# Moving the next batch's x transposes and Q projection ahead by two units in the early batches of a cross-attention and mixture-of-experts layer

## The chip, the cores and the metric

The kernel runs on one core of one Trainium2 chip, in one launch. The metric is the device time of a run in microseconds. The kernel before took 378.15 us (median of 3 runs, 377.25 to 378.17).

## What is computed

One layer on x of shape (8, 256, 256): eight batches of 256 tokens, each token a row of 256. Cross-attention with 16 heads of 16 runs against a context of 77 rows per batch, then a feed-forward part with a shared expert and 16 routed experts, one of them per token. Everything is float32. Cut to what matters:

```
qh, kh, vh = proj(layernorm(x), Wq, bq), proj(ctx, Wk, bk), proj(ctx, Wv, bv)
scores = einsum('bhqd,bhkd->bhqk', qh, kh) * HD ** -0.5
scores = where(mask == 0, -1e9, scores)
out = einsum('bhqk,bhkd->bhqd', softmax(scores), vh)
x = x + out @ Wo.T + bo
y = layernorm(x)
shared = silu(y @ w_gate.T) * (y @ w_up.T) @ w_down.T
x = x + shared + sum over experts of (sigmoid(score) * y through the top expert)
```

## The kernel before

**Stages.** Up to some 190 us the attention runs, batch after batch. Then come the router, the shared expert for the last three batches, and the routed experts in 20 steps of gathered rows. From the fourth batch on (`EARLY = 3`, the flag `shared` in the code) each attention batch also carries the shared expert's matmuls for the batch three before it (`early`). Batches 0 to 2 don't have them; they are the early batches that the change is about. They are written out one by one by `batches` (`n` is 0, 1, 2); the batches in the middle are a hardware loop, and the last is again written out.

**A batch.** It has 8 units `k` (half of the heads of one channel block for 128 queries), taken in four pairs `j`. For a pair TensorE makes the scores (`score_pair`, L629), VectorE takes the mask's minimum out of PSUM (L1193) and the maximum (L1200), ScalarE takes the exponentials unit by unit (`exponential`, L994, four instructions each), VectorE sums and inverts (L1204, L1208), GpSimd divides (`normalise`, L491). TensorE transposes the probabilities (`transpose_prob`, L643), two blocks for an even unit and three for an odd one, four units behind; ScalarE copies them out of PSUM (`read_probT`, L1003); TensorE multiplies them with the values (`attend_pair`, L659), eight units behind; ScalarE copies the result (`read_attT`, L988) and TensorE projects it (`project_out`, L672).

**What the next batch needs.** During a batch, keys and values of the next one are made on TensorE (`project_k`, L587; `project_v`, L594) and read by VectorE (`read_kv`, L1169 and L1173); SP then spreads the values over a block matrix with twelve small copies (`place_values`, L320), on which the first `attend_pair` of that batch waits. The normalised x of the next batch is transposed (`transpose_xn`, L603), copied by ScalarE (`read_xnT`, L975), multiplied with Wq (`project_q`, L614) and read with its bias by ScalarE (`read_q`, L980). The first `score_pair` of the next batch stands at unit 7 and waits for that read.

**What sets the order.** Every engine runs its own list in order, and the lists are written out by hand: the `batch` functions of the five engines say which call stands at which unit `k`. Engines meet through semaphores alone. In the order of TensorE, unit `k` holds `attend_pair` (even units), `transpose_prob`, and behind odd units `score_pair` for the next pair, after which there is a gap into which one of the moved pieces is put. Two waits matter for the change: `transpose_prob(k)` waits until the copy of unit `k-2` has left its PSUM bank, and `project_q` waits both for `read_xnT` and for the values to have been read, since they share a bank:

```
if bank != bank_o:
    pe.wait_ge(val_ready, b + 1)
pe.wait_ge(xnT_out, b + 1)
```

In ScalarE's list of an early batch, `ahead` puts the probability copies of units 0, 2 and 4 before the exponentials of that unit:

```
ahead = not shared and k in (0, 2, 4)
```

Of the kernel before, what the change touches and what calls it, by code (L numbers as in the profile page):

```python
# [32 lines left out]
def xattn_moe(nc, x, ctxT, mask, wqkvoT, qkbias, vobias, wrT, wguT, wdT, wexp, out):  # L33
    B, S, D = x.shape
# [31 lines left out]
    with ctx:  # L66
# [206 lines left out]
        def unit_at(q, s, k):  # L273

            if k >= 0:
                return q, s, k
            return (q, 0, k + UB) if s else (q - 1, 1, k + UB)
# [304 lines left out]
        def _(pe):  # L582
# [15 lines left out]
            def transpose_xn(q, s):  # L598
                b = 2 * q + s
                pe.wait_ge(xn_ready, 2 * (b + 1))  # L600
                for c in range(DC):
                    for t in range(QT):
                        mm = pe.transpose(ps[:, bank_m[1], c * S + t * P:c * S + (t + 1) * P],  # L603
                                          xn[:, t, c * P:(c + 1) * P], ident[:, :])
                mm.then_inc(xnT_psum, 1)
# [116 lines left out]
            def batch(q, s, n):  # L722

                b = 2 * q + s
                nq, ns = (q + 1, 0) if s else (q, 1)
                pq, pp = (q, 0) if s else (q - 1, 1)
                last = n == B - 1
                shared = n is None or n >= EARLY
                for k in range(UB):
                    if k == 6 and shared and not last:  # L730
                        pe.wait_ge(early_h, FC * (2 * q + (s - EARLY)) + 3)
                        project_q(nq, ns, bank_m[0])
                    if k % 2 == 0 and n != 0:
                        attend_pair(*unit_at(q, s, k - V_LAG), n != 1)
                    if k == 1 and shared:
                        early_transpose(2 * q + (s - EARLY), 1 - s)
                    if k == 7 and shared:
                        early_down_tile(1 - s, 1)
                    if k >= T_LAG or n != 0:
                        transpose_prob(*unit_at(q, s, k - T_LAG), n != 0 or k >= T_LAG + 2)  # L740
                    if k % 2 == 1 and k < UB - 1:
                        score_pair(q, s, k + 1, True)
                    elif k == UB - 1 and not last:
                        score_pair(nq, ns, 0, True)
                    if k == 3 and shared:
                        early(q, s, 3, last)
                    if k == 3 and not shared:
                        if n not in (0, 1):
                            pe.wait_ge(x1_added, b - 1)
                        transpose_xn(nq, ns)  # L750
                    if k == 5 and not shared:
                        project_q(nq, ns, bank_m[0])
                    if k == (0 if shared else 1) and not last:
                        pe.wait_ge(ctx_ready[ns], 16 * (nq + 1))
                        pe.wait_ge(q_out, DC * (b + 1))
                        project_k(ns)
                        project_v(ns, bank_m[0], 2 * K)
                    if k == 2 and not last and shared:
                        if n not in (0, 1):
                            pe.wait_ge(x1_added, b - 1)  # L760
                        transpose_xn(nq, ns)
                    if k == 7 and n != 0:
                        project_out(pq, pp, last)
                    if k not in (3, 7) and shared:
                        early(q, s, k, last)
                    if k == 0 and n == EARLY - 1:
                        pe.wait_ge(w_ffn_in, 48)
# [196 lines left out]
            last = NSTEP - 1  # L964
# [7 lines left out]
        def _(act):  # L972
# [4 lines left out]
            def read_q(q, s, bank):  # L977
                act.wait_ge(q_psum, 2 * q + (s + 1))
                for c in range(DC):
                    act.activation(qT[s][:, c, :], ps[:, bank, c * S:(c + 1) * S], ACT.Identity,  # L980
                                   bias=bq_scaled[:, c:c + 1], scale=SCALE).then_inc(q_out, 1)
# [8 lines left out]
            def exponential(q, s, k):  # L990
                j, at = k // 2, k % 2 * HU
                act.wait_ge(s_top, UB // 2 * (2 * q + s) + (j + 1))
                for h in range(at, at + HU):
                    ins = act.activation(prob[j][:, h, :], prob[j][:, h, :], ACT.Exp, bias=negtop[j][:, h:h + 1])  # L994
                ins.then_inc(exp_done, 1)

            def read_probT(q, s, k, started):
                b = 2 * q + s
                act.wait_ge(pt_psum, UB * b + (k + 1))
                if started:  # L1000
                    act.wait_ge(pv_done, UB // 2 * (b - 1) + (k // 2 + 1))
                lo, hi = (2, NCH) if k % 2 else (0, 2)
                act.activation(probT[k // 2][:, lo:hi, :].rearrange("p j n -> p (j n)"), ps[:, bank_pt[k % 2], 0:(hi - lo) * P],  # L1003
                               ACT.Copy).then_inc(pt_out, 1)
# [11 lines left out]
            def batch(q, s, n):  # L1016
                nq, ns = (q + 1, 0) if s else (q, 1)
                pq, pp = (q, 0) if s else (q - 1, 1)
                g = 2 * q + (s - EARLY)
                shared = n is None or n >= EARLY  # L1020
                for k in range(UB):
                    ahead = not shared and k in (0, 2, 4)
                    if ahead and (k >= T_LAG or n != 0):
                        read_probT(*unit_at(q, s, k - T_LAG), n not in (0, 1) or (n == 1 and k >= T_LAG))
                    exponential(q, s, k)
                    if shared:
                        if k == 2:
                            gate_tanh(g, 0, bank_f)
                        if k == 5:
                            gate_tanh(g, 2, bank_m[0])  # L1030
                        if k == 6:
                            gate_tanh(g, 3, bank_f)
                    if k == 6 and n != B - 1:
                        read_q(nq, ns, bank_m[0])
                    if k == 1 and shared:
                        read_xn2T(g, bank_f)
                    if not ahead and (k >= T_LAG or n != 0):
                        read_probT(*unit_at(q, s, k - T_LAG), n not in (0, 1) or (n == 1 and k >= T_LAG))
                    if k == (2 if shared else 3) and n != B - 1:
                        read_xnT(nq, ns)  # L1040
                    if k == 3 and shared:
                        gate_tanh(g, 1, bank_f)
                    if k == 6 and n != 0:
                        read_attT(pq, pp)
# [457 lines left out]
```

## Time and profile before

| | |
|---|---|
| median of 3 runs | 378.15 us (377.25 to 378.17) |
| the profiled execution | 380.02 us, span from first to last instruction 378.2 us |
| TensorE busy | 342.9 us, 91% of the span |
| VectorE, ScalarE, GpSimd busy | 185.9, 161.9, 149.6 us |
| mean granted clock of TensorE | 0.977 of full speed |
| DMA | 58.68 MB, mean 155 GB/s |

Busy shares are means over stages that have different limits. For one stage, the start times of an engine's instructions in order (the timeline) tell more: in the brackets behind a row stands how long the engine sat idle before it and what released it. The granted clock is the share of 2.4 GHz at which TensorE was let run; 0.50 is 1.2 GHz. Times of TensorE's matmuls overlap a little, because they are pipelined.

### The profile page before, as it was taken

Reading aid. Unit: us, or ns where it says so; the run is one execution under the profiler, and the core shown is the slowest. Engines: PE = TensorE matmul, PEld = TensorE weight load, DVE = VectorE, ACT = ScalarE, POOL = GpSimd, SP = SyncE. Lnnn points to the kernel's source line nnn. Section 1 sums busy time; section 2 is a strip of 40 time slices with the busy share of each in tenths; the row PEclk is TensorE's granted clock in tenths of the full one; section 3 lists DMA queues with packets and bytes.
Section 4 is the critical chain, followed back from the end, with each engine's and each line's share of the span. In section 5 each row is a group of like instructions: output and inputs, shape, how many; then the busy total and the mean of one; then the engine's idle time right before and its main releaser. Section 6 shows DMA issues by size and latency. Waiting matters only on the chain.

```text
span 378.2 us, 9029 instructions
## 1 busy us (share of the span) xinstructions
PE 342.9 (91%) x2972; PEld 216.1 (57%) x2972; DVE 185.9 (49%) x439; ACT 161.9 (43%) x472; POOL 149.6 (40%) x234
## 2 busy tenths in 40 slices
PE   2887988999999999999889999997998999999990
PEld 2455555777777777776657887543353444444440
DVE  4487698895886958957543942112121111111110
ACT  1276679665674745657441311222323233333320
POOL 7353537251442522513221021127656455565431
PEclk9995899999999999999999999999999999999996
DMA  7422020202002496011016998665648697798500
GB/s 213 185 50 55 5 50 5 77 10 74 8 3 75 159 419 183 28 34 33 29 57 240 406 272 332 219 238 169 205 136 297 227 333 262 254 314 322 193 18 19
DMA packets 34294, 58.68 MB, mean 155 GB/s; under 512 B 17987, under 2 KB 25173, under 8 KB 30808
## 3 DMA queue, kind: packets, MB, share of 16 engines
q1 hardware_dynamic: 27672, 50.80, 39.6%
q0 software_dynamic: 2880, 6.31, 5.0%
q10 hardware_dynamic: 3712, 1.22, 1.4%
q8 instruction: 13, 0.21, 0.2%
q14 instruction: 17, 0.14, 0.1%
HBM read 149.94 MB, written 6.82 MB: 415 GB/s over the span
## 4 chain that ended last, share of the span: by engine, by line
PE 37%; issue 25%; POOL 17%; DVE 10%; ACT 4%; DMA 3%; POOLq 1%; DVEq 0%; ACTq 0%
PE ps L691 7%; POOL xs L540 5%; PE ps L629 5%; POOL attT L548 5%; PE ps L697 5%; PE ps L643 4%; PE ps L672 4%; PE ps L659 3%; DMA rows<-score 3%; POOL pool_carrier L529 3%; POOL out L555 3%; DVE negtop L1200 3%; DVE arena L1193 3%; PE ps L614 2%; PE ps L594 2%
## 5 line engine op out<-in xcount | busy, mean ns | idle before, releaser
L994 ACT ACTIVATE arena<-arena,negtop 128x77 f32<-128x77 f32 x256 | 69.6, 351 | 34.6 <-DVE negtop L1200 34.6
L491 POOL TENSOR_TENSOR arena<-arena,rden 128x616 f32<-128x616 f32 x32 | 39.1, 1222 | 113.2 <-DVE rden L1208 113.2
L1433 DVE TENSOR_TENSOR act_g<-act_g,ps 128x512 f32<-128x512 f32 x20 | 13.7, 687 | 82.5 <-PE ps L914 62.1
L529 POOL TENSOR_TENSOR pool_carrier<-neghalf 1x1 f32<-1x1 f32 x60 | 11.0, 183 | 75.8 <-DVE qT L1440 36.6
L691 PE MATMUL ps<-xn2T,w_gu 128*128 (+1 forms) x160 | 39.4, 389 | 0.5 <-ACT xn2T L1008 0.5
L914 PE MATMUL ps<-own,qT 128*32 128x512 f32 x320 | 36.4, 594 | 2.7 <-DMA own<-w_experts 1.3
L691 PEld LDWEIGHTS ps<-xn2T,w_gu 128*128 128x128 f32 x160 | 28.8, 190 | 9.9 <-issue 3.8
L914 PE MATMUL ps<-arena,qT 128*32 128x512 f32 x288 | 32.8, 595 | 1.1 <-DMA arena<-w_experts 0.8
L629 PE MATMUL ps<-arena,qT 64*128 64x308 f32 x128 | 27.7, 512 | 5.6 <-ACT qT L980 5.6
L1193 DVE TENSOR_TENSOR arena<-ps,spread 128x616 f32<-128x616 f32 x32 | 25.4, 794 | 14.3 <-PE ps L629 13.0
L1098 ACT ACTIVATE qT<-ps 128x256 f32<-128x256 f32 x20 | 7.7, 383 | 53.2 <-PE ps L898 53.1
L643 PE MATMUL ps<-ident,arena 128*128 128x128 f32 x160 | 29.0, 289 | 1.5 <-POOL arena L491 0.8
L1200 DVE TENSOR_REDUCE negtop<-arena 128x8 f32<-128x616 f32 x32 | 25.5, 795 | 1.1
L1204 DVE TENSOR_REDUCE den<-arena 128x8 f32<-128x616 f32 x32 | 25.1, 784 | 0.0
L555 POOL DMA_INDIRECT out<-qT,token x20 | 20.4, 1020 | 10.9 <-issue 10.2
L643 PEld LDWEIGHTS ps<-ident,arena 128*128 128x128 f32 x160 | 18.3, 144 | 9.8 <-issue 7.4
L914 PEld LDWEIGHTS ps<-own,qT 128*32 128x32 f32 x320 | 10.7, 109 | 21.7 <-issue 19.8
L540 POOL DMA_INDIRECT xs<-rows,token x20 | 20.7, 1035 | 4.2 <-issue 1.3
L825 PE MATMUL ps<-xn2T,w_gu 128*128 128x256 f32 x96 | 22.2, 382 | 0.0
L548 POOL DMA_INDIRECT attT<-base,token x20 | 20.7, 1036 | 3.4 <-issue 3.4
L1440 DVE TENSOR_TENSOR qT<-ps,attT 128x256 f32<-128x256 f32 x20 | 8.5, 424 | 26.3 <-PE ps L939 18.4
L697 PE MATMUL ps<-w_d,hT 128*128 128x256 f32 x80 | 18.3, 382 | 1.5 <-DVE hT L1250 1.4
(156 smaller groups left out, 569.1 us busy)
## 6 DMA issues: line engine op xcount, KB each, us to landing
own<-w_experts SPq DMA_DIRECT2D x44, 1024.0 KB
arena<-w_experts SPq DMA_DIRECT2D x40, 1024.0 KB
own<-w_experts SPq DMA_DIRECT2D x44, 512.0 KB
arena<-w_experts SPq DMA_DIRECT2D x40, 512.0 KB
arena<-x SPq DMA_DIRECT2D x8, 256.0 KB, 2.9
xn2T<-w_experts SPq DMA_DIRECT2D x2, 1024.0 KB, 6.3
x<-w_experts SPq DMA_DIRECT2D x4, 512.0 KB, 7.4
rows<-xn_now SPq DMA_DIRECT2D x7, 256.0 KB, 2.9
```

Of the source, the lines that this page charges most:

```text
L491: pool.tensor_tensor(prob[j], prob[j], rden[j][:, :].rearrange("p (h o) -> p h o", o=1).to_broadcast([P, HC, K]), ALU.mult).then_inc(norma ...
L540: pool.indirect_dma_start(xs[i % 2][:, :], None, rows, token_of(i), bounds_check=T - 1, oob_is_err=False).then_inc(xs_in[i % 2], 16)
L548: pool.indirect_dma_start(xb[i % 2], None, base, token_of(i), bounds_check=T - 1, oob_is_err=False).then_inc(xb_in[i % 2], 16)
L555: pool.indirect_dma_start(tokens, token_of(i), ys[i % 2], None, bounds_check=T - 1, oob_is_err=False).then_inc(ys_out[i % 2], 16)
L629: pe.matmul(ps[:, bank_s[g], 0:HU * K], qT[s][half, c, t * P:(t + 1) * P], kblk[s][half, c, :, :].rearrange("p h k -> p (h k)"), start=Tru ...
L643: mm = pe.transpose(ps[:, bank_pt[k % 2], (j % 2 if j < 2 else j - 2) * P:(j % 2 + 1 if j < 2 else j - 1) * P], pair[k // 2][:, j * P:(j + ...
L691: mm = pe.matmul(ps[:, bank, part * S:(part + 1) * S], w_gu[:, k, col:col + P], xn2T[:, k, bass.ds(g * S, S)], start=(k == 0), stop=(k == ...
L697: mm = pe.matmul(ps[:, bank_f, t * D:(t + 1) * D], hT[hs][:, k, t * P:(t + 1) * P], w_d[:, k, :], start=(k == 0), stop=(k == FC - 1))
L914: mm = pe.matmul(ps[c * TS:(c + 1) * TS, bank, 0:FF], xsT[:, k, c * TS:(c + 1) * TS], homes[c][:, col:col + FF], start=(k == 0), stop=(k = ...
L994: ins = act.activation(prob[j][:, h, :], prob[j][:, h, :], ACT.Exp, bias=negtop[j][:, h:h + 1])
L1193: dve.tensor_tensor(prob[j].rearrange("p (g h) k -> p g h k", g=2), ps[:, bank_s[0]:bank_s[1] + 1, 0:HU * K].rearrange("p g (h k) -> p g h ...
L1200: dve.tensor_reduce(negtop[j][:, :], prob[j], AX_X, ALU.max, negate=True).then_inc(s_top, 1)
```

## The change

In the three early batches TensorE makes keys, values and the transposes of the next x all in the gap behind unit 1's scores, and Q in the gap behind unit 3's; before, the transposes stood behind unit 3 and Q behind unit 5. ScalarE copies the transposes after the exponentials of unit 2 (before: unit 3), and reads Q ahead of those of unit 5 (before: after those of unit 6). The other batches and the other engines keep their order.

```diff
@@ TensorE, batch @@
                     if k == 3 and shared:
                         early(q, s, 3, last)
                     if k == 3 and not shared:
-                        if n not in (0, 1):
-                            pe.wait_ge(x1_added, b - 1)
-                        transpose_xn(nq, ns)
-                    if k == 5 and not shared:
                         project_q(nq, ns, bank_m[0])
                     if k == (0 if shared else 1) and not last:
                         pe.wait_ge(ctx_ready[ns], 16 * (nq + 1))
                         pe.wait_ge(q_out, DC * (b + 1))
                         project_k(ns)
                         project_v(ns, bank_m[0], 2 * K)
-                    if k == 2 and not last and shared:
+                    if k == (2 if shared else 1) and not last:
                         if n not in (0, 1):
                             pe.wait_ge(x1_added, b - 1)
                         transpose_xn(nq, ns)
@@ ScalarE, batch @@
                     ahead = not shared and k in (0, 2, 4)
                     if ahead and (k >= T_LAG or n != 0):
                         read_probT(*unit_at(q, s, k - T_LAG), n not in (0, 1) or (n == 1 and k >= T_LAG))
+                    if k == 5 and not shared:
+                        read_q(nq, ns, bank_m[0])
                     exponential(q, s, k)
...
-                    if k == 6 and n != B - 1:
+                    if k == 6 and shared and n != B - 1:
                         read_q(nq, ns, bank_m[0])
...
-                    if k == (2 if shared else 3) and n != B - 1:
+                    if k == 2 and n != B - 1:
                         read_xnT(nq, ns)
```

TensorE, batch 0, from the keys of batch 1 to the scores that open batch 1 (L587 keys, L594 values, L629 scores, L603 x transposes, L643 probability transposes, L614 Q). Before:

```order
L587 MATMUL ps<-ctx_in,arena 128x77 x4
L594 MATMUL ps<-arena,ctx_in 77x256 x2
L629 MATMUL ps<-arena,qT 128x308 x2
L603 MATMUL ps<-ident,arena 128x128 x4
L643 MATMUL ps<-ident,arena 128x128 x5
L629 MATMUL ps<-arena,qT 128x308 x2
L614 MATMUL ps<-spread,arena 128x256 x4
L643 MATMUL ps<-ident,arena 128x128 x5
L629 MATMUL ps<-arena,qT 128x308 x2
```

The same stretch with the change:

```order
L587 MATMUL ps<-ctx_in,arena 128x77 x4
L594 MATMUL ps<-arena,ctx_in 77x256 x2
L603 MATMUL ps<-ident,arena 128x128 x4
L629 MATMUL ps<-arena,qT 128x308 x2
L614 MATMUL ps<-spread,arena 128x256 x4
L643 MATMUL ps<-ident,arena 128x128 x5
L629 MATMUL ps<-arena,qT 128x308 x2
L643 MATMUL ps<-ident,arena 128x128 x5
L629 MATMUL ps<-arena,qT 128x308 x2
```

The x transposes (L603) and Q (L614) each moved ahead of one score pair; Q now stands before the probability transposes of units 0 and 1 (the first L643 row).

ScalarE, batch 0, from unit 2's exponentials on (negtop1 to negtop3: exponentials of pairs 1 to 3, four instructions a unit; L975 the x copy, L980 the Q read, L1003 probability copies). Before:

```order
L994 ACTIVATE arena<-arena,negtop1 128x77 x8
L975 ACTIVATE spread<-ps 128x512
L1003 ACTIVATE arena<-ps 128x256
L994 ACTIVATE arena<-arena,negtop2 128x77 x8
L1003 ACTIVATE arena<-ps 128x384
L994 ACTIVATE arena<-arena,negtop3 128x77 x4
L980 ACTIVATE qT1<-ps,bq_scaled 128x256 x2
L1003 ACTIVATE arena<-ps 128x256
L994 ACTIVATE arena<-arena,negtop3 128x77 x4
L1003 ACTIVATE arena<-ps 128x384
```

The same stretch with the change, where each of these lines has a number 4 lower:

```order
L990 ACTIVATE arena<-arena,negtop1 128x77 x4
L971 ACTIVATE spread<-ps 128x512
L990 ACTIVATE arena<-arena,negtop1 128x77 x4
L999 ACTIVATE arena<-ps 128x256
L990 ACTIVATE arena<-arena,negtop2 128x77 x4
L976 ACTIVATE qT1<-ps,bq_scaled 128x256 x2
L990 ACTIVATE arena<-arena,negtop2 128x77 x4
L999 ACTIVATE arena<-ps 128x384
L990 ACTIVATE arena<-arena,negtop3 128x77 x4
L999 ACTIVATE arena<-ps 128x256
```

The x copy now splits pair 1's exponentials and the Q read splits pair 2's; the probability copy of unit 0 still stands before the first exponentials of pair 2.

## Rows read from the trace of the kernel before

**Rows 1.** Waits, 15 to 72 us: waiting group, releaser, us in total, times, longest.

```profile
PE ps L629 <- ACT qT L980: 5.6, 4, 2.5
```

**Rows 2.** Timeline of TensorE, batch 0: start us, us, line, tiles, count, idle before.

```profile
22.44 0.66 PE L603 MATMUL ps<-ident,arena 128*128 128x128 f32 x4
23.87 0.77 PE L643 MATMUL ps<-ident,arena 128*128 128x128 f32 x5 [0.77 <-POOL arena L491]
...
25.28 1.99 PE L614 MATMUL ps<-spread,arena 128*128 128x256 f32 x8
...
30.46 1.40 PE L629 MATMUL ps<-arena,qT 64*128 64x308 f32 x4 [2.52 <-ACT qT L980]
31.79 1.08 PE L659 MATMUL ps<-arena 128*32 128x128 f32 x16
```

**Rows 3.** Timeline of VectorE, batch 0: the read of the values.

```profile
22.82 0.41 DVE L1173 TENSOR_TENSOR val<-ps,b_vo 77x256 f32<-77x256 f32 x1
```

**Rows 4.** Timeline of ScalarE, batch 0.

```profile
21.61 2.11 ACT L994 ACTIVATE arena<-arena,negtop 128x77 f32<-128x77 f32 x8 [1.07 <-DVE negtop L1200]
23.63 0.57 ACT L975 ACTIVATE spread<-ps 128x512 f32<-128x512 f32 x1
24.34 0.38 ACT L1003 ACTIVATE arena<-ps 128x256 f32<-128x256 f32 x1
24.80 2.11 ACT L994 ACTIVATE arena<-arena,negtop 128x77 f32<-128x77 f32 x8
...
29.60 0.81 ACT L980 ACTIVATE qT<-ps,bq_scaled 128x256 f32<-128x256 f32 x2
```

**Rows 5.** Timeline of SP: the copies of batch 0's values.

```profile
20.01 10.42 SPq L320 DMA_DIRECT2D arena<-val  x12
```

**Rows 6.** DMA issues, 15 to 50 us: tiles, count, KB each, median us to landing.

```profile
ctx_in<-ctxT SPq DMA_DIRECT2D x3, 77.0 KB, 1.9
```

**Rows 7.** Busy us by stretch (instructions): engines, granted clock, DMA share, GB/s.

```profile
29.99:40.24 10.25, 9.78 (x58) 5.88 (x59) 6.84 (x12) 4.80 (x18) 4.14 (x4) 0.50 0.25 50
31.79:40.03 8.24, 8.24 (x56) 5.17 (x54) 5.82 (x11) 3.00 (x11) 3.06 (x3) 0.50 0.27 57
51.67:56.15 4.48, 4.48 (x55) 2.99 (x54) 3.72 (x6) 2.75 (x10) 1.22 (x1) 1.00 0.27 68
80.00:100.00 20.00, 19.93 (x143) 14.78 (x142) 14.78 (x38) 10.51 (x34) 5.68 (x7) 1.00 0.17 40
```

**Rows 8.** Timeline of TensorE, start of the program and batches 1 to 3.

```profile
8.62 1.09 PE L603 MATMUL ps<-ident,arena 128*128 128x128 f32 x4 [1.29 <-DVE arena L1156]
...
39.02 1.08 PE L659 MATMUL ps<-arena 128*32 128x128 f32 x16
...
48.99 0.79 PE L629 MATMUL ps<-arena,qT 64*128 64x308 f32 x4 [1.08 <-ACT qT L980]
49.75 1.99 PE L672 MATMUL ps<-arena,attT 128*128 128x256 f32 x8
...
55.57 0.65 PE L659 MATMUL ps<-arena 128*32 128x128 f32 x16
...
57.56 0.66 PE L603 MATMUL ps<-ident,arena 128*128 128x128 f32 x4
58.15 0.64 PE L659 MATMUL ps<-spread,arena 128*32 128x128 f32 x16
...
65.03 0.79 PE L629 MATMUL ps<-arena,qT 64*128 64x308 f32 x4 [1.08 <-ACT qT L980]
65.79 1.99 PE L672 MATMUL ps<-arena,attT 128*128 128x256 f32 x8
```

**Rows 9.** Timeline of ScalarE, batch 2.

```profile
56.62 0.38 ACT L1003 ACTIVATE spread<-ps 128x256 f32<-128x256 f32 x1 [1.15 <-PE ps L643]
...
60.01 2.11 ACT L994 ACTIVATE arena<-arena,negtop 128x77 f32<-128x77 f32 x8
...
65.14 0.59 ACT L988 ACTIVATE attT<-ps 128x512 f32<-128x512 f32 x1
```

## The prediction

> **What bounds the kernel now.** I read first who waits for whom, then the start times on TensorE, ScalarE and VectorE over batches 0 to 2, then the granted clock of a few stretches. The first view shows what the change is aimed at: between 15 and 72 us TensorE's score matmuls wait 5.6 us in four waits for ScalarE's read of Q [rows 1]. Three of them stand where the first scores of the next batch start: 2.52 us at 30.46 [rows 2], 1.08 us at 48.99 and at 65.03 [rows 8]. The fourth, the remaining 0.9, lies before batch 0, which the change does not touch. From 80 us on TensorE is busy for 19.93 of 20 us [rows 7] and nothing else sets the pace, so a delay that enters there stays, and so does a gain.
>
> The second thing to see is the clock. After the 2.52 us without a matmul the granted clock is 0.50 from 29.99 to 40.24 us, which is 1.2 GHz instead of 2.4 [rows 7]. What it costs can be read off two stretches with the same work (one attention group, its transposes, one score pair, keys and values, 56 and 55 matmuls): 8.24 us in batch 1, 4.48 us in batch 2 [rows 7], so **3.8 us**. The waits of 1.08 us brought no such fall.
>
> **The change, part by part.** No instruction is added or removed. In batches 0 to 2 the transposes of the normalised x (four matmuls) move ahead by two units and so does Q; on ScalarE the copy of the transposes moves ahead of the exponentials of unit 3, and the read of Q ahead of those of unit 5. SP's and GpSimd's orders are as they were: no DMA is moved. What counts is who stands behind a moved instruction that must wait.
>
> *TensorE, third gap.* Q now waits there for the transposes' copy (and for the values to have left its PSUM bank). Behind Q stand the probability transposes of unit 0, then the scores of units 6 and 7. Before, these ran first and Q (1.99 us) filled the time while the other engines worked on those scores [rows 2].
>
> *ScalarE.* In front of the exponentials of unit 4 stands the copy of the probability transposes of unit 0, and it cannot run before TensorE has made them, now behind Q. The Trainium skill (TensorE: Matmul & The Clock Gate, Architectural detail) calls ScalarE's queue a strict FIFO. A ScalarE that could pass over the waiting copy would start those exponentials about when it did before. This trace has no copy that waits long before ready exponentials, so it cannot show it.
>
> **Batch 0.** The x transposes take 0.66 us and change places with the score pair ahead of them; that pair ended at 22.44 and so ends at 23.1 [rows 2]. ScalarE does the exponentials of unit 2 from 21.61 (half of 2.11), to 22.65, then the copy, 0.57, to 23.2 [rows 4]; the values are read by 22.82 + 0.41 = 23.2 too [rows 3]. Q runs from 23.3 to 25.2. The probability transposes that began at 23.87 begin at 25.2; their copy follows 0.47 later (23.87 to 24.34) and the exponentials 0.46 after that (24.34 to 24.80) [rows 2, 4]: 26.1 instead of 24.80. Then 1.05 to 27.2, the Q read (0.81, in a row of instructions about 0.7) to 27.9, unit 5's exponentials to 28.9, the copy of unit 1's transposes, which they hold up, 0.5 to 29.4, the transposes of unit 3, which wait for that copy, 0.45. The scores of batch 1 start at 29.8: the wait of 2.52 us shrinks by 0.6 only, and has a new cause. Next is late: the first attention group needs the twelve value copies of SP, whose issue ends at 20.01 + 10.42 = 30.43 as before [rows 5]; the last of the twelve (0.87 each) starts at 29.6, and the shortest landing of a row is 1.9 us [rows 6]: 31.5, against 31.79 now [rows 2]. The gain is therefore bounded by 0 (they land just before 31.79) and 0.6 (they don't matter); I take **-0.3**, by the landing row. From the end of unit 6's scores at 26.65 to 31.5 TensorE has some 1.5 us of work (the transposes of units 2 and 3, 0.77 [rows 2], and one score pair, 0.79 [rows 8]) and idles 3.3, more than the 2.5 us that brought the clock down; I take the fall and the return at 40.24 as unchanged.
>
> **Batch 1.** At the lower clock the moved transposes cost 1.09 us (the row at 8.62 has them before TensorE had worked long) and not 0.66 [rows 8]. The attention group of 39.02 starts at 40.1 and runs in 0.65, the transposes 0.7; the scores of unit 4 start at 41.45 [rows 8]. ScalarE's copy comes at 40.75 + 0.47 = 41.2, exponentials 0.27 later, 1.02 to 42.5, the x copy to 43.05. TensorE stands idle from 42.2; Q runs 43.15 to 45.1, the next attention group to 45.65, the copy at 46.1, unit 4's exponentials at 46.4. From there 1.02 + 0.7 + 1.02 + 0.47 + 0.45 (exponentials, Q read, exponentials, copy, transposes) lead to the next batch's scores at 50.05. The output projection hangs on ScalarE's copy of the attention, which stands behind unit 6's exponentials: 49.6 + 1.0 + 0.27 + 0.59 = 51.4, against 49.75 [rows 8]: **+1.65**.
>
> **Batch 2**, counted without what came before. Keys and values end at 55.57; the x transposes take 0.59 (57.56 to 58.15) from there [rows 8], so the scores of unit 4 run 57.45 to 58.2. ScalarE's copy of 56.62 comes at 57.2, the exponentials of unit 2 end at 58.5, the x copy at 59.1 [rows 9]. Q runs 59.2 to 61.1, attention to 61.7, the copy at 62.2, unit 4's exponentials at 62.4 against 60.01 [rows 9]: 2.4 us late, of which the earlier Q read gives back little. The same five steps (3.7) give the next scores at 66.1 against 65.03, and the output projection at 65.6 + 1.0 + 0.27 + 0.59 = 67.5 against 65.79 [rows 8, 9]: **+1.7**. VectorE's sums and the layer norm behind them come as late, but the shared batch asks for them only some 5 us after the output projection.
>
> **Sum.** -0.3 + 1.65 + 1.7 = +3.05 us. Against the profiled execution's own 380.02 that is 383.1; the median of the runs shown stands 1.87 below that execution, so I forecast 378.15 + 3.05 = **381.2**. The three terms are good to some 0.5 each: 379.7 to 382.7.
>
> **Rivals.**
> *The clock does not fall.* The longest stretch without a matmul in batch 0 becomes some 2.0 us, between a wait of 1.08 that left the clock alone and one of 2.52 that did not. Then 3.8 us go, and batch 1 costs 1.7 like batch 2: -0.3 + 1.7 + 1.7 - 3.8 = -0.7, or 377.4, not slower. It decides if the clock in the stretch after 30 us is 1.00. Against it: three idle pieces so close together. The Trainium skill (TensorE: Matmul & The Clock Gate, Part 1) has the slow clock as the default, which activity lifts, by how busy TensorE has lately been; by it shorter and interrupted gaps could keep the clock, and the time would be this rival's. 0.10.
> *One more fall.* The ends of batches 1 and 2 get the same new pair of gaps, some 1.6 and 0.6 us around one score pair, where there was one of 1.08. If the clock falls there once: +3.8, 385.0; 0.22. Twice: 388.8; 0.03.
> *The change does what it says*, Q is off the path, all three waits (4.68 us) go: 373.5. It needs ScalarE's copy not to hold up unit 4, which the order speaks against. 0.04.
> *The loss is taken up later*, by a wait on a transfer behind the attention stage that does not move: no change, 378.1. The stretch behind 80 us, without idle time on TensorE, speaks against it. 0.05.
>
> **How the numbers follow.** The forecast keeps 0.56. About 0.3% (1.1 us) is what a measurement can tell from no change. Slower: 0.56 + 0.22 + 0.03 = 0.81. The first rival lies at -0.7 with an error of 0.5, near the bound; half of its 0.10 counts as faster: 0.05 + 0.04 = 0.09; the rest, 0.05 + 0.05 = 0.10, is no change. The range reaches from 378.0 (the loss taken up) to 385.6 (one more fall, and its error) and leaves out 0.17.
>
> **What would show it.** In the new profile the copies of unit 0's transposes on ScalarE should wait 1.4 to 1.6 us for TensorE in each of the three batches, Q in batches 1 and 2 should wait some 0.9 us for the x copy, and the score matmuls' waits for the Q read should be gone, replaced by waits of unit 3's transposes for a probability copy. The clock should be 0.50 in one stretch of some 10 us after 30 us. The first scores of batch 3 should start some 2.5 us late, the output projection behind them some 3 us. The prediction is wrong if unit 4's exponentials are not late, or if the clock stays at 1.00 there or falls a second time.

## The result and the profile after

The change makes the kernel slower: 385.27 us (median of 10 runs, 383.86 to 387.65) against 378.86 us of the kernel before in the same comparison, 6.4 us more, and a ratio of 1.0189 with a 95% interval of 1.0151 to 1.0228, so 5.7 to 8.6 us. The ratio leaves out runs of the kernel before that lie over 1.5% above its fastest, so it is not the quotient of the medians. A second comparison, some time later, gave 383.95 against 379.59 us, 1.0119 (1.0077 to 1.0161), 2.9 to 6.1 us. The forecast was +3.05 us. The profiled execution of the first comparison took 387.74 us, with a span of 386.0 and a mean granted clock of 0.967.

TensorE's timeline after the change, from the keys of batch 1 to the first scores of batch 4 (columns as before: start us, us, engine, line, tiles, count, idle before and its releaser; L614 is Q, L643 probability transposes, L629 scores, L659 attention, L672 the output projection):

```profile
19.41 1.11 PE L587 MATMUL ps<-ctx_in,arena 128*128 128x77 f32 x8
...
22.95 1.97 PE L614 MATMUL ps<-spread,arena 128*128 128x256 f32 x8 [0.41 <-DVE val L1171]
24.75 0.71 PE L643 MATMUL ps<-ident,arena 128*128 128x128 f32 x5
...
28.78 0.52 PE L643 MATMUL ps<-ident,arena 128*128 128x128 f32 x3 [1.69 <-ACT arena L999]
29.23 1.40 PE L629 MATMUL ps<-arena,qT 64*128 64x308 f32 x4
31.69 1.08 PE L659 MATMUL ps<-arena 128*32 128x128 f32 x16 [1.06 <-DMA arena<-val]
...
42.67 1.97 PE L614 MATMUL ps<-spread,arena 128*128 128x256 f32 x8 [0.99 <-ACT spread L971]
...
49.23 0.52 PE L643 MATMUL ps<-ident,arena 128*128 128x128 f32 x3 [1.66 <-ACT arena L999]
49.68 1.40 PE L629 MATMUL ps<-arena,qT 64*128 64x308 f32 x4
51.00 2.99 PE L672 MATMUL ps<-arena,attT 128*128 128x256 f32 x8
...
61.32 1.97 PE L614 MATMUL ps<-spread,arena 128*128 128x256 f32 x8 [0.99 <-ACT spread L971]
...
67.88 0.52 PE L643 MATMUL ps<-ident,arena 128*128 128x128 f32 x3 [1.66 <-ACT arena L999]
68.32 0.79 PE L629 MATMUL ps<-arena,qT 64*128 64x308 f32 x4
69.53 3.23 PE L672 MATMUL ps<-arena,attT 128*128 128x256 f32 x8 [0.42 <-ACT attT L984]
...
95.93 0.79 PE L629 MATMUL ps<-arena,qT 64*128 64x308 f32 x4
```

The waits of the first scores for the read of Q, 2.52 and twice 1.08 us in [rows 2, 8], are gone at the ends of the three batches. In their place stands a wait of 1.66 to 1.69 us one group earlier, of unit 3's transposes for a probability copy, and Q itself waits 0.99 us for the copy of x in batches 1 and 2. ScalarE's timeline of batch 0, which answers to [rows 4], shows where that copy is held up:

```profile
22.23 0.57 ACT L971 ACTIVATE spread<-ps 128x512 f32<-128x512 f32 x1
22.71 1.10 ACT L990 ACTIVATE arena<-arena,negtop 128x77 f32<-128x77 f32 x4
25.17 0.38 ACT L999 ACTIVATE arena<-ps 128x256 f32<-128x256 f32 x1 [1.36 <-PE ps L643]
25.45 1.09 ACT L990 ACTIVATE arena<-arena,negtop 128x77 f32<-128x77 f32 x4
26.45 0.82 ACT L976 ACTIVATE qT<-ps,bq_scaled 128x256 f32<-128x256 f32 x2
```

ScalarE stands 1.36 us before unit 0's copy, whose transposes TensorE makes behind Q, and unit 4's exponentials come behind it. In batches 1 and 2 that wait is 1.71 and 1.72 us. VectorE's maxima for unit 4 were ready 2.2 us before it in batch 1, at 42.59 + 0.80 = 43.39, so ScalarE did not pass over the waiting copy:

```profile
42.59 0.80 DVE L1198 TENSOR_REDUCE negtop<-arena 128x8 f32<-128x616 f32 x1
45.62 0.38 ACT L999 ACTIVATE arena<-ps 128x256 f32<-128x256 f32 x1 [1.71 <-PE ps L643]
```

The waits between 15 and 75 us (columns as in [rows 1]):

```profile
PE ps L643 <- ACT arena L999: 5.0, 3, 1.7
ACT arena L999 <- PE ps L643: 4.8, 3, 1.7
...
PE ps L614 <- ACT spread L971: 2.0, 2, 1.0
...
PE ps L629 <- ACT qT L976: 0.9, 1, 0.9
```

The 5.6 us that the scores waited for the read of Q are down to the 0.9 us ahead of batch 0; 5.0 us stand at the copy and 2.0 at Q. The clock is the rest, as the experiments show. Busy time by stretch (columns as in [rows 7]; the third number from the end is the granted clock):

```profile
29.20:39.40 10.20, 9.14 (x45) 5.98 (x45) 6.94 (x13) 4.82 (x18) 3.83 (x4) 0.50 0.24 51
49.70:53.00 3.30, 3.30 (x10) 2.12 (x10) 3.20 (x7) 2.50 (x9) 1.28 (x1) 0.50 0.10 23
70.20:73.40 3.20, 3.20 (x23) 2.08 (x21) 2.87 (x6) 1.76 (x7) 0.14 (x1) 0.50 0.28 87
80.00:100.00 20.00, 19.93 (x143) 14.96 (x142) 15.14 (x38) 12.08 (x41) 7.38 (x8) 1.00 0.16 40
```

Besides the stretch at 1.2 GHz after batch 0, as long as before, there are two new ones, each some 3.4 us long, where the output projection at the end of batches 1 and 2 runs (2.99 and 3.23 us instead of 1.99).

### The profile page after: what moved, and what is told of

Its sections match the earlier page's. It is cut to its first block, busy times and chain, and to the rows that moved or that the text cites. A ratio compares the mean times of both kernels' runs of the same rounds, so it can differ in the third digit from the quotient of the medians.

```text
span 386.0 us, 9029 instructions
## 1 busy us (share of the span) xinstructions
PE 346.7 (90%) x2972; PEld 218.7 (57%) x2972; DVE 186.6 (48%) x439; ACT 161.9 (42%) x472; POOL 149.9 (39%) x234
## 4 chain that ended last, share of the span: by engine, by line
PE 38%; issue 25%; POOL 17%; DVE 5%; ACT 5%; DMA 3%; SPq 3%; POOLq 1%; DVEq 0%; ACTq 0%
PE ps L691 7%; POOL xs L540 5%; POOL attT L548 5%; PE ps L697 5%; PE ps L629 4%; PE ps L672 4%; PE ps L643 4%; PE ps L659 4%; PE ps L614 3%; DMA rows<-score 3%; POOL pool_carrier L529 3%; ACT arena L990 3%; POOL out L555 3%; SPq L320 2%; PE ps L594 2%
## 5 line engine op out<-in xcount | busy, mean ns | idle before, releaser
L910 PE MATMUL ps<-own,qT 128*32 128x512 f32 x320 | 38.1, 618 | 3.0 <-DMA own<-w_experts 1.7
L691 PE MATMUL ps<-xn2T,w_gu 128*128 (+1 forms) x160 | 39.4, 389 | 0.5 <-ACT xn2T L1004 0.5
L643 PE MATMUL ps<-ident,arena 128*128 128x128 f32 x160 | 29.0, 289 | 5.5 <-ACT arena L999 5.0
L629 PE MATMUL ps<-arena,qT 64*128 64x308 f32 x128 | 27.9, 515 | 0.9 <-ACT qT L976 0.9
L643 PEld LDWEIGHTS ps<-ident,arena 128*128 128x128 f32 x160 | 18.3, 143 | 14.0 <-issue 11.9
L555 POOL DMA_INDIRECT out<-qT,token x20 | 20.4, 1022 | 10.9 <-issue 10.1
L540 POOL DMA_INDIRECT xs<-rows,token x20 | 20.7, 1037 | 4.2 <-issue 1.2
L999 ACT ACTIVATE arena<-ps 128x256 f32<-128x256 f32 (+1 forms) x32 | 13.8, 431 | 16.5 <-PE ps L643 16.5
```

Of the source, the lines that this page charges most:

```text
L540: pool.indirect_dma_start(xs[i % 2][:, :], None, rows, token_of(i), bounds_check=T - 1, oob_is_err=False).then_inc(xs_in[i % 2], 16)
L555: pool.indirect_dma_start(tokens, token_of(i), ys[i % 2], None, bounds_check=T - 1, oob_is_err=False).then_inc(ys_out[i % 2], 16)
L629: pe.matmul(ps[:, bank_s[g], 0:HU * K], qT[s][half, c, t * P:(t + 1) * P], kblk[s][half, c, :, :].rearrange("p h k -> p (h k)"), start=Tru ...
L643: mm = pe.transpose(ps[:, bank_pt[k % 2], (j % 2 if j < 2 else j - 2) * P:(j % 2 + 1 if j < 2 else j - 1) * P], pair[k // 2][:, j * P:(j + ...
L691: mm = pe.matmul(ps[:, bank, part * S:(part + 1) * S], w_gu[:, k, col:col + P], xn2T[:, k, bass.ds(g * S, S)], start=(k == 0), stop=(k == ...
L910: mm = pe.matmul(ps[c * TS:(c + 1) * TS, bank, 0:FF], xsT[:, k, c * TS:(c + 1) * TS], homes[c][:, col:col + FF], start=(k == 0), stop=(k = ...
```

## The experiments

Two marks in TensorE's timeline frame all that the change touches: the start of the keys of batch 1 (first L587 behind batch 0's scores) and the first scores of batch 4. Between them, before the change:

```profile
19.81 1.11 PE L587 MATMUL ps<-ctx_in,arena 128*128 128x77 f32 x8
...
90.56 0.79 PE L629 MATMUL ps<-arena,qT 64*128 64x308 f32 x4
```

That is 70.75 us, with one stretch of 10.25 us at 0.50 in it. After the change it is 95.93 - 19.41 = 76.52: **5.8 us more**. Some 0.3 us of that are not the change's. SP issued the value copies that batch 1's first attention group waits for from 20.01 us on in both executions, but the first mark came 0.4 us earlier after the change, because the scores just ahead of it were shorter in that execution (before, then after):

```profile
18.48 1.40 PE L629 MATMUL ps<-arena,qT 64*128 64x308 f32 x4
```

```profile
18.49 0.99 PE L629 MATMUL ps<-arena,qT 64*128 64x308 f32 x4
```

So a length between the marks is good to some 0.4 us. The table gives this length, the stretches at 0.50 between the marks and the measured time of each kernel. "Kept busy" means that idle matmuls, whose result nothing reads, fill TensorE's gaps; the sections below say where.

| kernel | between the marks, us | stretches at 0.50, us | median, us | ratio to before (95%) |
|---|---|---|---|---|
| before | 70.75 | 10.25 | 378.9 | |
| changed | 76.52 | 10.2, 3.4, 3.4 | 385.27 | 1.0189 (1.0151 to 1.0228) |
| changed, again | 75.65 | 10.2, 3.4 | 383.95 | 1.0119 (1.0077 to 1.0161) |
| changed, kept busy | 70.47 | none | 378.68 | 1.0009 (0.9967 to 1.0050) |
| before, kept busy | 67.29 | none | 374.19 | 0.9897 (0.9838 to 0.9956) |
| changed, kept busy late | 73.92 | 10.2 | 382.25 | 1.0070 (1.0037 to 1.0103) |
| copy behind exponentials | 72.82 | 10.2 | 382.64 | 1.0134 (1.0065 to 1.0204) |
| the same, kept busy | 69.04 | none | 376.43 | 0.9914 (0.9883 to 0.9944) |
| Q behind unit 4 | 70.30 | 6.8 | 380.60 | 1.0084 (1.0049 to 1.0119) |
| x transposes alone | 68.71 | none | 380.87 | 1.0080 (1.0036 to 1.0123) |
| Q read late | 74.02 | 6.8, 3.4 | 384.82 | 1.0178 (1.0113 to 1.0243) |
| before, Q read earlier | 69.02 | 6.8 | 379.33 | 1.0033 (0.9999 to 1.0066) |
| the same, kept busy | 66.62 | none | 373.89 | 0.9916 (0.9883 to 0.9948) |

The length between the marks is one execution's, and so are the stretches; the median is over many. Each ratio is against runs of the kernel before that were taken with that kernel (their medians are 378.9, 379.4, 378.2 and 379.6 us), so ratios can be set side by side, medians only roughly.

### Does the clock make part of the loss? The changed kernel, kept busy

The order stays as changed; idle matmuls stand ahead of the transposes of unit 3 (they run at unit 7), of batch 1's first attention group and of the output projections.

```diff
+            def keep_busy(count):
+                for i in range(count):
+                    pe.matmul(ps[:, bank_f, 0:D], w_qkvo[:, 0, 0, 0:P], w_qkvo[:, 3, 0, :], start=True, stop=True)
...
+                    if k == 0 and n == 1:
+                        keep_busy(3)
                     if k % 2 == 0 and n != 0:
                         attend_pair(...)
...
+                    if k == 7 and not shared:
+                        keep_busy(3)
                     if k >= T_LAG or n != 0:
                         transpose_prob(...)
...
+                    if k == 7 and n in (1, 2):
+                        keep_busy(1)
                     if k == 7 and n != 0:
                         project_out(pq, pp, last)
```

> The changed kernel with idle matmuls (128 x 256, result unused, into a PSUM bank that is free in these batches) in TensorE's gaps: three ahead of unit 7's probability transposes in batches 0 to 2, three ahead of batch 1's first attention group, one ahead of the output projection. Theory (TensorE's idle gaps bring its clock down, which makes about half of the loss): the clock is 1.00 from 20 us on; the two new falls (2.6 us) and the one that was there before (3.8 us) go, what stays is the 2.7 us of the order: some 378 us. Rival (the falls have another cause, or cost nothing): the falls stay, 385 us or more by the added work.

Measured: 378.68 us. The stretch from 20 to 90 us, all at full clock:

```profile
20.00:90.00 70.00, 65.45 (x505) 45.81 (x504) 58.27 (x131) 48.31 (x168) 32.00 (x32) 1.00 0.16 34
```

The marks in it, batch 1's first attention group (L659) and the output projections at the ends of batches 1 and 2 (L672):

```profile
17.71 1.11 PE L587 MATMUL ps<-ctx_in,arena 128*128 128x77 f32 x8
...
30.17 0.65 PE L659 MATMUL ps<-arena 128*32 128x128 f32 x16
...
45.82 1.95 PE L672 MATMUL ps<-arena,attT 128*128 128x256 f32 x8
...
63.34 1.95 PE L672 MATMUL ps<-arena,attT 128*128 128x256 f32 x8
...
88.18 0.79 PE L629 MATMUL ps<-arena,qT 64*128 64x308 f32 x4
```

Idle matmuls in the gaps, and no other edit, take 6.05 us from the length between the marks (76.52 to 70.47). So the gaps bring the clock down, and its three falls cost 6 us. The Trainium skill (TensorE: Matmul & The Clock Gate, Part 1) has the slow clock as the default that activity lifts; this trace agrees, with 1.00 throughout where the gaps are filled, against three stretches at 0.50 where they are not.

### The kernel before, kept busy

```diff
                     elif k == UB - 1 and not last:
+                        if not shared:
+                            keep_busy(5 if n == 0 else 2)
                         score_pair(nq, ns, 0, True)
```

> The kernel before with such idle matmuls ahead of the next batch's first scores: five in batch 0 (gap 2.52 us), two in batches 1 and 2 (gap 1.08 us). Theory: no fall of the clock at 30 us, 3.8 us faster than before, some 375 us. Rival (batch 1 is held by something else than the clock, for example by the copies of the values): 378 to 379 us.

Measured: 374.19 us, and the clock is 1.00 from 20 to 90 us. The same rows:

```profile
17.82 1.12 PE L587 MATMUL ps<-ctx_in,arena 128*128 128x77 f32 x8
...
30.17 0.65 PE L659 MATMUL ps<-arena 128*32 128x128 f32 x16 [0.44 <-DMA arena<-val]
...
44.29 1.99 PE L672 MATMUL ps<-arena,attT 128*128 128x256 f32 x8
...
60.34 1.99 PE L672 MATMUL ps<-arena,attT 128*128 128x256 f32 x8
...
85.11 0.79 PE L629 MATMUL ps<-arena,qT 64*128 64x308 f32 x4
```

The fall after batch 0 was worth 70.75 - 67.29 = 3.46 us between the marks. From batch 1's first attention group to its output projection, where the first mark plays no part, it is (49.75 - 31.79) - (44.29 - 30.17) = 3.84, the 3.8 that the forecast had read off [rows 7]. At full clock the change costs 70.47 - 67.29 = **3.2 us**, which is its order alone. The medians of the two kept-busy kernels differ by more, 4.5 us (378.68 and 374.19); of the rest, 0.9 lies behind the second mark in the two profiles, and its cause was not looked for. This kernel is also faster than both the kernel before and the changed one, by nine matmuls whose result nothing uses.

### Where the new falls belong: kept busy at the ends of batches 1 and 2 alone

```diff
+                    if k == 7 and n in (1, 2):
+                        keep_busy(3)
                     if k >= T_LAG or n != 0:
                         transpose_prob(...)
...
+                    if k == 7 and n in (1, 2):
+                        keep_busy(1)
                     if k == 7 and n != 0:
                         project_out(pq, pp, last)
```

> The changed kernel with idle matmuls at the ends of batches 1 and 2 alone (three ahead of unit 7's transposes, one ahead of the output projection), none around the end of batch 0. Theory (the two new falls are worth 2.6 us, the one in batch 1 3.5 us): the two falls at 49 and 70 us go, the one at 29 us stays: 382 to 383 us. Rival (the ends of batches 1 and 2 cost the same at either clock): 385 us.

Measured: 382.25 us, as the theory has it; the old fall stays and the two new ones are gone:

```profile
17.59 1.12 PE L587 MATMUL ps<-ctx_in,arena 128*128 128x77 f32 x8
...
29.93 1.08 PE L659 MATMUL ps<-arena 128*32 128x128 f32 x16 [0.34 <-ACT arena L1007]
...
49.15 1.95 PE L672 MATMUL ps<-arena,attT 128*128 128x256 f32 x8
...
91.51 0.79 PE L629 MATMUL ps<-arena,qT 64*128 64x308 f32 x4
```

73.92 us: the two new falls are worth 76.52 - 73.92 = 2.6, the long one 73.92 - 70.47 = 3.45, about the same as in the kernel before. With that the 5.8 us are accounted for, to some 0.4: 3.2 of order and 2.6 of clock. Two smaller terms cancel in this sum, the 0.3 us of the first mark and the old fall, which cost 0.3 less here: (49.15 - 29.93) - (45.82 - 30.17) = 3.57 against 3.84.

### The changed kernel again

> The changed kernel once more, beside the other two on the same chip: 385 us, with falls of the clock at 29 us and at the ends of batches 1 and 2. If the falls after batches 1 and 2 are an accident of one execution, this trace has none of them.

Measured: 383.95 us, with the stretch after batch 0 and one of the two new falls (from 49.1 to 52.5 us); at the end of batch 2 the clock stayed up, with gaps of 1.66 and 0.42 us there as in the other execution. So a fall behind such gaps is likely, not certain. The same holds for the old gap, see the experiment on the x transposes.

### ScalarE's order: the copy behind the exponentials

```diff
-                    ahead = not shared and k in (0, 2, 4)
+                    ahead = not shared and k in (0, 2)
```

> The changed kernel, but ScalarE copies unit 0's probability transposes behind unit 4's exponentials, not ahead of them. Theory (ScalarE's order makes the loss): the wait of some 1.4 to 1.7 us in front of unit 4's exponentials is gone in all three batches, so they start when VectorE has the maxima; half to one us per batch comes back, about 1.2 us over all, and up to 2.6 us more if a second and third fall of the clock go with it: 381 to 384 us against 385.3 of the changed kernel. Rival (Q's place on TensorE alone makes the loss): unit 4's exponentials stay as late as they are, 385 to 386 us.

Measured: 382.64 us, as the theory has it. In this trace no copy holds up unit 4's exponentials; the falls at the ends of batches 1 and 2 are gone with the gaps of 1.66 us. There are two gaps now at each of these ends, 0.68 ahead of unit 3's transposes and 0.79 ahead of the output projection. In batch 0 the granted clock is 1.00 from 26.5 to 27.4 us and 0.50 from 27.6 to 37.6. So it falls while the scores behind unit 3's transposes run, and no gap since the first mark (17.66) had been longer than 0.92 us:

```profile
26.72 0.52 PE L643 MATMUL ps<-ident,arena 128*128 128x128 f32 x3 [0.92 <-ACT arena L999]
27.17 1.13 PE L629 MATMUL ps<-arena,qT 64*128 64x308 f32 x4
```

To tell the order from the clock, the same with idle matmuls as in the kept-busy changed kernel:

> The changed kernel with unit 0's copy behind unit 4's exponentials and idle matmuls as in the kept-busy changed kernel, so that the clock takes no part. Theory (ScalarE's order is worth 1.1 us by itself, the rest of that edit's gain was one or two falls less): 1.1 us under the kept-busy changed kernel (378.7), 377.6 us, and still some 2 to 3 us over the kept-busy kernel before (374.2). Rival (the place of the copy is worth nothing at full clock): 378.7 us.

Measured: 376.43 us, 69.04 us between the marks against 70.47. Of the 1.4 us, 0.3 lie ahead of batch 1's first attention group, where the first mark is uncertain; batches 1 and 2 give 0.6 each. So the place of the copy is worth some 1.2 us at full clock, about the 1.1 expected. The kernel is still 1.8 us over the kept-busy kernel before (67.29): the copy is over a third of the order's cost, and the rest lies in TensorE's own order.

### Q one unit later

```diff
-                    if k == 3 and not shared:
+                    if k == 4 and not shared:
                         project_q(nq, ns, bank_m[0])
```

> The changed kernel with Q one unit later on TensorE, behind the probability transposes of unit 0, which ScalarE waits for. Theory (the copy that waits for Q makes the loss): unit 4's exponentials start 1.4 to 1.7 us sooner, the Q read then waits some 0.5 us for Q: about 1 us per batch less than the changed kernel, about what putting the copy behind the exponentials gave, 382 to 383.5 us. Rival (Q ahead of unit 6's scores makes the loss): 385 us, as the changed kernel.

Measured: 380.60 us, better than expected. ScalarE's copy of unit 0 no longer waits for Q, and Q's read waits 0.17 us in batch 0. The stretch at 0.50 was 6.8 us long here; a stretch of that length cost 2.4 us in the pair with Q read earlier (69.02 and 66.62, below). Less that, the length is some 67.9 (an estimate), 0.6 over the kept-busy kernel before, where the changed kernel has 3.2. So in this execution most of the order's cost hangs on one unit's place of Q: ahead of the transposes that ScalarE waits for, or behind them. It is one of this kernel's fastest executions, though (378.77 of 378.21 to 383.57 us). Over the runs the kernel is still slower than the kernel before, 1.0084 (1.0049 to 1.0119), and no kept-busy version of it was run, so how much of the 3.2 us this one place saves in general is not shown.

### The x transposes alone

The changed kernel, with Q put back to unit 5 and its read behind unit 6's exponentials.

> One part of the change alone: x transposes behind unit 1's scores and their copy behind unit 2's exponentials; Q and its read stay at units 5 and 6. Theory (both moves cost): the four transposes now delay the scores of unit 4 by 0.6 us in each batch, of which batch 0's is hidden by the wait for the copies of the values: 1.2 to 1.7 us over the kernel before, 380.5 to 381 us, with the wait of 1.1 us for the Q read still there. Rival (only Q's move costs, the transposes have room): the same as before, 379 us.

Measured: 380.87 us, and 68.71 us between the marks without any fall: 1.4 us over the kept-busy kernel before. Between the marks the theory's size is right. Over the runs the loss is 1.0080 (1.0036 to 1.0123), 1.4 to 4.6 us, and this execution without a fall in the early batches is one of the faster ones (379.16 us). It also shows that the gap of batch 0 does not always bring the clock down. TensorE's timeline there:

```profile
28.96 0.79 PE L629 MATMUL ps<-arena,qT 64*128 64x308 f32 x4 [2.52 <-ACT qT L976]
30.18 0.64 PE L659 MATMUL ps<-arena 128*32 128x128 f32 x16 [0.43 <-DMA arena<-val]
```

The same 2.52 us as in [rows 2], and the scores behind it take 0.79 us, not 1.40.

### Q read late

The changed kernel with ScalarE's read of Q back behind unit 6's exponentials; TensorE keeps the changed order.

> The changed kernel, but ScalarE reads Q behind unit 6's exponentials, as before the change. Theory (the loss comes from the copy that waits for Q on TensorE; the early read only moves 0.7 us from behind unit 6 to ahead of unit 5): the wait of the next batch's scores for the Q read comes back, the wait for the copy stays: 0.2 to 0.5 us per batch worse, 385.5 to 387 us. Rival (the early read, which holds up unit 5's exponentials by 0.7 us in each of three batches, is the main cost): 2 us better, 383 us.

Measured: 384.82 us, 1.0178 (1.0113 to 1.0243). The scores wait for the read of Q again (3.9 us in three waits) and the transposes of unit 3 still wait for the copy (2.8 us in three). The interval holds both measurements of the changed kernel, so what the earlier read by itself is worth isn't told apart; that it is the main cost (383 us) isn't borne out, and neither is the theory's 385.5 to 387 us.

### Reading Q earlier without touching TensorE

```diff
+                    if k == 6 and not shared:
+                        read_q(nq, ns, bank_m[0])
                     exponential(q, s, k)
...
-                    if k == 6 and n != B - 1:
+                    if k == 6 and shared and n != B - 1:
                         read_q(nq, ns, bank_m[0])
```

> The kernel before, TensorE's order untouched, with ScalarE's read of Q ahead of unit 6's exponentials instead of behind them, where ScalarE waits 0.7 to 1.3 us for VectorE's maxima anyway. Theory: the next batch's scores no longer wait for the read (some 1 us each), but the output projection waits for the attention copy instead, so 0.4 to 0.9 us per batch stay: 1.3 us faster than before over three batches, 378 us, if the fall of the clock in batch 1 stays (TensorE then waits for the copies of the values). Rival (the read of Q is not what bounds the end of a batch): 379 us or slower.

Measured: 379.33 us, 1.0033: no gain. The wait for the read is gone, and this is what stands in its place:

```profile
28.26 0.79 PE L629 MATMUL ps<-arena,qT 64*128 64x308 f32 x4 [0.47 <-POOL arena L485]
31.69 0.64 PE L659 MATMUL ps<-arena 128*32 128x128 f32 x16 [2.65 <-DMA arena<-val]
...
48.30 1.99 PE L672 MATMUL ps<-arena,attT 128*128 128x256 f32 x8 [0.68 <-ACT attT L988]
```

Counted from the first mark, batch 1's scores start 2.0 us earlier (28.26 - 19.65 against 30.46 - 19.81), and the attention group then waits 2.65 us for the copies of the values, so the gap only moves; in batches 1 and 2 the output projection waits 0.68 us for the attention copy. Between the marks the kernel is shorter than before (69.02), but the last stage took longer in that execution, and over the runs nothing is left.

With idle matmuls, five ahead of batch 1's first attention group and two ahead of the output projections:

> The same with idle matmuls in the gaps: five ahead of batch 1's first attention group, two ahead of the output projection in batches 1 and 2. Theory: no fall of the clock, 3.8 us and the 1.3 us of the read: some 374 us, 0.5 to 1 us under the kernel before with idle matmuls alone (374.2). Rival: no better than that one.

Measured: 373.89 us, 0.9916 (0.9883 to 0.9948), not to be told from the kept-busy kernel before (374.19). Both beat the kernel before and the changed one.

## Why the prediction was wrong

**What bounds, and the waits that go: right.** All three waits for the read of Q went and nothing behind 80 us took the loss up.

**The order's cost: right in sum, partly by luck.** Forecast +3.05; at full clock 3.2 (kept-busy kernels). The waits were right: ScalarE's before unit 0's copy was forecast at 1.4 to 1.6 us and came to 1.36, 1.71 and 1.72; Q's for the x copy at 0.9 came to 0.99. By batches, at full clock: batch 1, from its first attention group to the output projection at its end, took 45.82 - 30.17 = 15.65 against 44.29 - 30.17 = 14.12, +1.53, forecast +1.65. Batch 2, from one output projection to the next, took 17.52 against 16.05, +1.47, forecast +1.7. Batch 0 was forecast to give 0.3 back and gave nothing: from the first mark to the first attention group it took 12.46 against 12.35 (kept busy), and in the first profile the group starts at 31.69 against 31.79. It waits there for the value copies, which landed 0.2 us later than the forecast's 31.5. So the sum comes out because 0.4 too little in batch 0 and 0.35 too much in the others cancel.

Two readings on the way were wrong without harm. The forecast says that the trace of before has no copy that waits long in front of ready exponentials. It has one, if a shorter wait: at 56.62 in [rows 9] ScalarE stands 1.15 us before it, and the maxima for the exponentials behind it were ready at 55.44:

```profile
54.64 0.80 DVE L1200 TENSOR_REDUCE negtop<-arena 128x8 f32<-128x616 f32 x1
```

And the old fall kept its length but not its place: the clock was back at 39.4 us, not at 40.24, so batch 1's moved transposes took 0.91 us and not 1.09.

**The step that failed: the clock.** The sum took "the fall and the return at 40.24 as unchanged" and charged nothing for the clock at the ends of batches 1 and 2; the new falls there were a rival with a chance of 0.22 for one and 0.03 for two, at 3.8 us each. Both came in the first profile, one in the second; a second fall was also what the forecast itself had named as a sign of being wrong. Instead of the 3.8 us of the long stretch they cost 2.6 together, because each lasted 3.4 us and not 10. Their sum with the order's 3.2 is the 5.8 us between the marks; it lies inside the intervals of both comparisons (5.7 to 8.6, and 2.9 to 6.1). Of the 4.1 us between the forecast 381.2 and the measured 385.27, another 0.7 is the kernel before, 378.86 in this comparison and not 378.15. That the rival of one more fall stands at 385.0, next to the measured 385.27, is luck: it had one fall of 3.8, and the profile has two of 1.3.

What let the step fail, as far as the record shows, is that the forecast took ends of batches with a gap of some 1.6 us to be as safe as those with 1.08. At such ends the clock fell in three of four cases in the two profiles of the changed kernel (1.66 us, then up to 0.42). With Q read late (0.94 and 1.21 us) it fell in one of two; with 0.7 to 0.8 twice (the copy behind the exponentials, Q behind unit 4) or 1.08 once (before) it did not. The rival had its ground in a pair of gaps, but in the first profile the first new fall starts at 49.7 us, right behind the gap of 1.66 and ahead of any second one. Why a gap brings a fall in one place and not in the next stays open.

**The old fall isn't a constant either.** The mean granted clock of the kernel before's runs lies between 0.974 and 0.994, and 11 of 66 reach 0.991. The kernels kept busy at all three batch ends lie between 0.991 and 0.995 in every run, the changed kernel between 0.967 and 0.977. So part of what the change costs is, by this estimate, that it makes falls nearly certain that the kernel before has only in some executions. The forecast's 0.3% for what a measurement can tell was too small for the same reason: ten runs of the kernel before reach from 374.24 to 382.33 us. The forecast set one profile against a median as if that profile's clock were fixed.

**What stays open.** In the first profile the routed-expert stage takes longer too: from the first gather (L540) to the last scatter (L555) 378.20 - 228.34 = 149.86 us, before 370.38 - 223.16 = 147.22. There is another fall in it:

```profile
272.00:274.40 2.40, 2.40 (x16) 0.58 (x12) 0.00 (x0) 0.98 (x2) 2.04 (x5) 0.50 0.21 76
```

It stands behind a wait of TensorE for gathered rows, 1.2 us here, 2.5 in the second profile of the changed kernel, 3.4 with the x transposes alone, and 0.9 without a fall before. Six of the thirteen profiles have such a fall; those of the kernel before, of Q behind unit 4 and of all kept-busy kernels don't. That stage's code is the same in all of them. Whether the early batches have a hand in it, or the transfers of the single execution alone, was not tried. Whether it makes the difference between the two comparisons is not shown either; both profiles of the changed kernel have such a fall.

## What to carry to other kernels

When a matmul group that waits is moved ahead, look at who stands behind it on its own engine, and then at which engine has a read of that work at the head of its queue: here one copy, kept ahead of the exponentials, turned TensorE's detour into 1.4 to 1.7 us of standing still on ScalarE, and some 1.2 of the order's 3.2 us hung on its place. Price a gap on TensorE together with its neighbours and with the clock, and take the mean granted clock of several executions as part of the measurement, since a schedule can be cheap in one and dear in the next. A few matmuls with an unused result in gaps that can't be closed were worth more (1.0%) than any reordering tried.

## What was not expected

The granted clock falls after gaps much shorter than the one that the trace of before showed: 1.66 us idle before unit 3's transposes at the end of batch 1 was enough in both profiles of the changed kernel, and with the copy behind the exponentials no gap was over 0.92, while 2.52 us in one stretch left it at 1.00 in another execution. How long it stays down differs as much: 10.2, 6.8 and 3.4 us were seen, at prices of 3.5, 2.4 and 1.3 to 1.7 us between the marks. And filling the gaps cost little. Nearly all the unused matmuls ran in time in which TensorE waited (with Q read earlier they hold the output projection up by 0.3 us: it starts at 43.87, and the copy it needs ends at 43.02 + 0.59). The kept-busy kernels were faster than the same order without them: 1.0009 against 1.0189 and 1.0119 for the changed order, 0.9897 against 1 for the order before.
